# Attention written out and prepared two halves ahead, its masks applied by GpSimd after the exponential

### Which function is being tuned?

```python
def sdpa(q, k, v, mask):
    scores = jnp.einsum('bhqd,bhkd->bhqk', q, k) / np.sqrt(HD).astype(np.float32)
    scores = jnp.where(mask, scores, jnp.float32(-1e+30))
    probs = jax.nn.softmax(scores, axis=-1)
    return jnp.einsum('bhqk,bhkd->bhqd', probs, v)
...
x = x + global_latent_attn(rmsnorm(x, norm1_w), g_wq, g_kv_down, g_k_up, g_v_up, g_wo)
x = x + local_gqa_attn(rmsnorm(x, norm2_w), l_wq, l_wk, l_wv, l_wo)
...
x = L0_attn_hidden
x = x + _layernorm(_L0_attn_ref(_layernorm(x, axis=-1), ...), axis=-1)
x = x + _layernorm(_L0_ffn_ref(_layernorm(x, axis=-1), ...), axis=-1)
```

### What was edited?

The loop over the batches is written out, in a fixed order of 16 items, and each item is spread over four halves: norm, transposes, projections and rope two halves ahead of its attention; the split into parts and the way through DRAM one half ahead, in units 1 to 3; then the attention; then the output projection, one half behind, in units 4 and 5. All three PSUM banks for this work are handed round in one computed order, and QS, KS and OT alternate by the half's number. TensorE no longer adds the masks. GpSimd makes masks of ones and zeros and multiplies them into the exponentials, in place, one instruction for each exponential, over the columns that a mask can touch; the product with the values waits for it. Three smaller things go along: the scale of the RMS norm goes into the values, the squares and the norm of q and k, in place of the tensor xn; the two DRAM writes of k are one for both parts; the tail of a batch has new places.

```diff
+ITEMS = ([(0, b) for b in range(3)] + [(1, 0)] + [(l, b - 2 * l) for b in range(3, B) for l in range(2)]
+         + [(1, B - 2), (1, B - 1)])
+NK = len(ITEMS)
+ITEM = {item: k for k, item in enumerate(ITEMS)}
+HALVES = range(-2, NK + 1)
+CHUNK0 = [sum(NCH[l] for l, _ in ITEMS[:k]) for k in range(NK + 1)]
+HRING, VRING, NPR = 5, 3, 3
...
+PARTS = (2, 0, 1)
+PARTS_AT = (1, 2, 3)
+OUT_AT = (4, 5)
+NORM0_AT = (0, 1, 2, 3)
+NORM1_AT = (6, 7)
+TURN_AT = 7
+PROJECT_AT = (8, 9, 11, 12)
+QK_AT = (14, 15)
+TAIL_EARLY = dict(stats=(0, 1, 2, 3, 5), f_turn=(6, 7), logits=9, picks=10, ranks=13, slots=14)
+TAIL_LATE = dict(stats=(6, 7, 8, 9, 10), f_turn=(11, 12), logits=13, picks=13, ranks=15, slots=15)
+TAIL_IN = {2 * b + 5: b for b in range(5)} | {14: 5, 15: 6, 16: 7}
+
+
+def tail_in(k):
+    return TAIL_IN.get(k)
+
+
+def tail_places(k):
+    return TAIL_LATE if k >= 14 else TAIL_EARLY
...
-        mask_b = [sb(f"mask_b{l}", [P, CONST[f"mask{l}"][1]], BF16) for l in range(2)]
+        keep = [sb(f"keep{l}", [P, CONST[f"mask{l}"][1]]) for l in range(2)]
...
+            def restack(k):
+
+                r = k % 2
+                if k >= 2:
+                    for n in two:
+                        sp.wait_ge(k_stacked[r][n], 16 * (k // 2))
+                    for g in range(KVH):
+                        sp.wait_ge(q_stacked[r][g], 16 * (k // 2))
+                for i, n in enumerate(PARTS):
+                    sp.wait_ge(hi_done, 3 * k + i + 1)
+                    sp.wait_ge(*freed(("parts", k, n)))
+                    if n < 2:
+                        for part in two:
+                            sp.dma_start(q_stack[r][n, part].rearrange("d h s -> h d s"), hl_q[:, n, part, :].bitcast(F32)
+                                         ).then_inc(unstacked[n], 16)
+                        continue
+                    for twin in range(2):
+                        sp.dma_start(k_stack[r][:, twin].rearrange("g d k s -> g d (k s)"),
+                                     hl_k[:, :, :].rearrange("p k s -> p (k s)").bitcast(F32)
+                                     ).then_inc(unstacked[n], 16)
+                if k >= 2:
+                    sp.wait_ge(exped, CHUNK0[k - 1])
+                sp.wait_ge(unstacked[2], UNSTACK[2] * (k + 1))
+                for n in two:
+                    ks = k_stack[r][n]
+                    sp.dma_start(KS[r][64 * n:64 * (n + 1), n::2, :].bitcast(F32),
+                                 bass.AP(ks.tensor, ks.offset, [[S, 4 * HD], [2 * 4 * HD * S, 2], [1, S]])
+                                 ).then_inc(k_stacked[r][n], 16)
+                for g in range(KVH):
+                    if g % 2 == 0:
+                        sp.wait_ge(unstacked[g // 2], UNSTACK[g // 2] * (k + 1))
+                    row = 64 * (g % 2)
+                    q = q_stack[r][g // 2, 0, 0, HPG * (g % 2)]
+                    sp.dma_start(QS[r][row:row + 64, g // 2, :].bitcast(F32),
+                                 bass.AP(q.tensor, q.offset, [[2 * HPG * S, 2 * HD], [0, 2], [1, HPG * S]])
+                                 ).then_inc(q_stacked[r][g], 16)
...
+                nc.gpsimd.tensor_scalar(keep[l][:, :], K(f"mask{l}"), 0.0, None, ALU.is_ge).then_inc(setup_g, 1)
+            pool.wait_ge(setup_g, VRING + 4)
+
+            def mask_unit(k, u):
+                l = ITEMS[k][0]
+                for n, (kt, h0, nh, per) in chunks_of(l, u):
+                    c, w, nb = CHUNK0[k] + n, width(l, kt), nh // per
+                    mw = CONST["mask1"][1] if l == 1 and w > P else P
+                    pool.wait_ge(exped, c + 1)
+                    p = spread(probs[:, c % 4, 0:1], [[512, nb], [w, per], [1, mw]])
+                    nc.gpsimd.tensor_tensor(p, p, spread(keep[l][:, 0:1], [[0, nb], [0, per], [1, mw]]), ALU.mult
+                                            ).then_inc(masked, 1)
+
+            def half(k):
+                tail, at = tail_in(k), tail_places(k)
+                for u in range(UNITS):
+                    if 0 <= k < NK:
+                        mask_unit(k, u)
+                    if k + 2 < NK and u in PROJECT_AT:
+                        t = PROJECT_AT.index(u)
+                        pool.wait_ge(*freed(("project", k + 2, t)))
                         nc.gpsimd.tensor_tensor(R[:, t, :], R[:, t, :], T2[:, t % 2, :], ALU.add
-                                                ).then_inc(rot_ready[l], 1)
+                                                ).then_inc(rot_ready, 1)
                 if tail is not None:
                     pool.wait_ge(slots_ready, tail + 1)
-                    alone(pool, passed_g)
                     for t in range(TT):
-                        for k in range(2):
-                            c = 2 * t + k
+                        for n in range(2):
+                            c = 2 * t + n
                             nc.gpsimd.indirect_dma_start(
                                 dram["xs"], bass.IndirectOffsetOnAxis(ap=slot_u[:, c:c + 1], axis=0),
                                 Ff[:, t, :], None).then_inc(scattered, 16)
-                    if not (isinstance(tail, int) and tail == B - 1):
-
-                        pool.wait_ge(scattered, 16 * 2 * TT * (tail + 1))
-                        pool.sem_inc(f_free, 1)
-
-            pool.sem_inc(f_free, 1)
-            program(pool, half, lambda l, b: None)
+
+            for k in HALVES:
+                half(k)
...
-                        mm(out, KS[l][:, g, kt * P:(kt + 1) * P], spread(q, [[S, per], [1, w]]),
-                           start=True, stop=False)
-                        out = spread(sc[:, 512 * (j // per):512 * (j // per) + 1], [[w, per], [1, mw]])
-                        last = mm(out, ident_b[:, :], spread(mask_b[l][:, 0:1], [[0, per], [1, mw]]),
-                                  start=False, stop=True)
+                        q = QS[r][:, g // 2, (h0 + j) * S + kt * P:(h0 + j) * S + kt * P + 1]
+                        last = mm(out, KS[r][:, g, kt * P:(kt + 1) * P], spread(q, [[S, per], [1, w]]),
+                                  start=True, stop=True)
                     last.then_inc(scored, 1)
...
+                pe.wait_ge(masked, CHUNK0[k] + mine[-1][0] + 1)
+                if kt == 0 and 4 * k + g > 0:
+                    pe.wait_ge(op_read, 4 * k + g)
...
+            def half(k):
+                tail, at = tail_in(k), tail_places(k)
                 for u in range(UNITS):
+                    if 0 <= k < NK:
+                        score_unit(k, u)
                         if u > 0:
+                            pv_unit(k, u - 1)
+                    if 0 <= k + 1 < NK and u in PARTS_AT:
+                        parts(k + 1, PARTS[PARTS_AT.index(u)])
+                    if 0 <= k - 1 < NK and u in OUT_AT:
+                        project_out(k - 1, OUT_AT.index(u))
+                    if k + 2 < NK and u == TURN_AT:
+                        for f in range(DH):
+                            turn(k + 2, f)
+                    if k + 2 < NK and u in PROJECT_AT:
+                        project(k + 2, PROJECT_AT.index(u))
                     if tail is not None:
                         if u in at["f_turn"]:
+                            turn_f(tail, at["f_turn"].index(u))
                         if u == at["logits"]:
+                            logits(tail)
                         if u == at["ranks"]:
+                            ranks(tail)
+                if 0 <= k < NK:
+                    pv_unit(k, UNITS - 1)
```

More of the change, by code:

```diff
@@ L348, in attend @@
         weights_v, weights_exp = sem("weights_v"), sem("weights_exp")
-        pads_ready, counts_ready, table_v = sem("pads_ready"), sem("counts_ready"), sem("table_v")
-        passed_s, passed_p, passed_v, passed_g = (sem(f"passed_{e}") for e in "spvg")
+        pads_ready, counts_ready = sem("pads_ready"), sem("counts_ready")
         block = ctx.enter_context(nc.Block())
[L354 to L410, removed]
+        BANK = bank_table()
@@ new lines, in filled, with freed, open_bank, done @@
+        def filled(key):
+            n, at = BANK[key]
+            return pr_full[n], at + 1
+        def freed(key):
+            n, at = BANK[key]
+            return pr_freed[n], at + 1
+        def open_bank(pe, key):
+            n, at = BANK[key]
+            if at > 0:
+                pe.wait_ge(pr_freed[n], at)
+            return PR[n]
+        def done(ins, key):
+            ins.then_inc(pr_full[BANK[key][0]], 1)
+        def release(ins, key):
+            ins.then_inc(pr_freed[BANK[key][0]], 1)
@@ L454, in half @@
                                  ).then_inc(xres_in, 16)
+                if 0 <= k + 1 < NK:
+                    restack(k + 1)
+                if k + 2 < NK and ITEMS[k + 2][0] == 0:
+                    b = ITEMS[k + 2][1]
+                    if b + 1 < B:
+                        sp.wait_ge(x_used, b + 1)
+                        load_x(b + 1)
+                if tail is not None:
```

(184 more changed lines are left out.)

660 lines of the change are left out of this document (235 added, 425 removed).

### What did one profiled run look like?

The page is one execution under the profiler, slowest core; times in us unless marked ns, Lnnn a source line. Parts: engine busy times, 40 slices in busy tenths (PEclk is TensorE's granted clock), DMA queues, the critical chain, the costliest instruction groups (busy, mean ns, idle before and its releaser), DMA issues. The chain is left out here.

```text
span 1634.5 us, 31622 instructions
## 1 busy us (share of the span) xinstructions
PE 1306.4 (80%) x9675; PEld 997.7 (61%) x9707; DVE 904.3 (55%) x2534; ACT 593.1 (36%) x1174; POOL 215.3 (13%) x222
## 2 busy tenths in 40 slices
PE   3577877687777967788785399999999999999940
PEld 2243433444434534354443399999999999999940
DVE  5234435546346364474655566657666675757536
ACT  1245443354343633445332223223323232323227
POOL 2000000200202102002021100011011011101004
PEclk9689988897888988898988599999999999999975
DMA  2442235523444245422543813030313213021026
GB/s 64 109 116 77 67 77 123 148 75 68 128 115 117 64 101 141 114 79 68 127 143 104 260 39 104 27 116 26 103 35 106 69 60 115 26 90 51 28 107 215
DMA packets 97566, 155.32 MB, mean 95 GB/s; under 512 B 9568, under 2 KB 68448, under 8 KB 93408
## 3 DMA queue, kind: packets, MB, share of 16 engines
q1 hardware_dynamic: 86752, 132.49, 29.7%
q0 software_dynamic: 6528, 17.90, 3.3%
q10 hardware_dynamic: 4224, 4.19, 0.8%
HBM read 99.93 MB, written 54.62 MB: 95 GB/s over the span
## 5 line engine op out<-in xcount | busy, mean ns | idle before, releaser
L589 PE MATMUL SC<-QS,KS 128*128 128x384 f32 (+1 forms) x576 | 274.1, 539 | 147.8 <-DMA QS<-q_stack 145.7
L731 ACT ACTIVATE probs<-SC 128x768 f32<-128x768 f32 (+1 forms) x320 | 260.7, 830 | 362.0 <-PE SC L592 359.2
L1267 PE MATMUL HB<-hx,hi 128*128 128x256 f32 x1152 | 327.7, 284 | 2.8 <-DVE lx L1383 2.8
L1267 PE MATMUL HB<-lx,hi 128*128 128x256 f32 x1152 | 324.2, 281 | 0.0
L1267 PE MATMUL HB<-hx,lo 128*128 128x256 f32 x1152 | 323.2, 281 | 0.0
L589 PEld LDWEIGHTS SC<-QS,KS 128*128 128x128 f32 x576 | 127.6, 222 | 216.3 <-issue 168.1
L1352 ACT ACTIVATE gate_s<-HB 128x256 f32<-128x256 f32 x288 | 108.0, 382 | 363.7 <-PE HB L1267 358.4
L1267 PEld LDWEIGHTS HB<-hx,hi 128*128 128x128 f32 x1152 | 218.3, 190 | 3.2 <-DVE lo L1369 3.2
L1267 PEld LDWEIGHTS HB<-hx,lo 128*128 128x128 f32 x1152 | 218.4, 190 | 0.0
L1267 PEld LDWEIGHTS HB<-lx,hi 128*128 128x128 f32 x1152 | 217.7, 189 | 0.0
L1413 DVE TENSOR_TENSOR prod<-gate_s,HB 128x256 f32<-128x256 f32 x288 | 120.8, 420 | 165.4 <-ACT gate_s L1352 125.4
(11 more groups left out here) (168 smaller groups left out, 1674.9 us busy)
## 6 DMA issues: line engine op xcount, KB each, us to landing
QS<-q_stack SPq DMA_DIRECT2D x64, 512.0 KB, 9.8
raw_w<-in_w SPq DMA_DIRECT2D x96, 256.0 KB, 3.3
xg<-xs SPq DMA_DIRECT2D x38, 258.0 KB, 2.6
q_stack<-hi_q SPq DMA_DIRECT2D x32, 256.0 KB
q_stack<-lo_q SPq DMA_DIRECT2D x32, 256.0 KB
KS<-k_stack SPq DMA_DIRECT2D x32, 256.0 KB, 7.5
got<-ys SPq DMA_DIRECT2D x8, 1024.0 KB, 7.7
Xin<-in_x SPq DMA_DIRECT2D x8, 512.0 KB, 13.5
```

Source lines behind the costliest of these rows:

```text
L589: mm(out, KS[l][:, g, kt * P:(kt + 1) * P], spread(q, [[S, per], [1, w]]), start=True, stop=False)
L731: nc.scalar.activation(spread(probs[:, n % 4, 0:1], [[512, nb], [1, cols]]), spread(SC[n % 2][:, 0:1], [[512, nb], [1, cols]]), ACT.Exp, s ...
L1267: last = mm(out, w[:, a, c], x[:, s, a, :], start=(a == 0 and p == 0), stop=(a == DH - 1 and p == 2))
```

### How long did it take before?

| | |
|---|---|
| time, median of 3 | 1640.24 us (1634.86 to 1643.47) |
| the profiled execution: its time, its span | 1636.32 us, 1634.5 us |
| TensorE busy | 1306.4 us (80%) |
| VectorE, ScalarE, GpSimd busy | 904.3 (55%), 593.1 (36%), 215.3 us (13%) |
| attention by window, 60 to 905 us | TensorE busy 652 of 845 us |
| experts, 1000 to 1550 us | TensorE busy 548.4 of 550 us |

### What was predicted before the run?

Only the attention, some 845 us, could change, with TensorE's order (652 us busy) setting the pace. Terms: -145 - 90 + 50 + 50 = -135 us, so 1505 us; 8 times in 10 between 1440 and 1600 us.

### What happened to the run time?

The edit cost 2.4% of the run time.

The changed kernel takes 1681.17 us (1675.91 to 1682.04), against 1641.86 us for the kernel before on the same chip: ratio 1.0235, interval 1.0189 to 1.0281. It is 2.35% slower. The forecast was 1505 us, 8.3% faster.

The account below looks back on a forecast made before the run.

Parts of the forecast that it names:

- The wait for q's way through DRAM goes, -145 us: First scores of a half wait 145.7 us for q from DRAM; splitting parts in units 1 to 3 removes it: -145 us.
- The mask additions go, -90 us: TensorE's 576 mask additions show 182.5 us, overlapped; at half a pair's pace, 0.16 us each, dropping them gives -90 us.
- GpSimd's load, 26 to 39 us in a half with rope additions and scatters: Attention: products of 27 or 22 us a half, rope additions 3.5 us, tail's scatters 8 us, against TensorE's about 35 us.
- What this load costs, +50 us in the light units: Light units of layer 1 hold 1.2 us of TensorE work against 1.8 us of mask, so TensorE waits: +50 us.
- The scatters stand ahead of the next mask, 7 us in each of seven halves, +50 us: On GpSimd, a tail's eight scatters precede the next half's first mask, 7 us in each of seven halves: +50 us.
- The rival, products at half the pace: GpSimd's strided, broadcast product runs at half the plain pace; kernel ends near 1760 us; with its like, one chance in eight.

### Why was the prediction wrong?

The main cause: masking by GpSimd costs far more than it saves. With the new order kept and the masks added by TensorE again, the kernel takes 1452.6 us, 11.4% faster than before; with GpSimd's products it takes 1681.2 us. So the change holds a gain of 187 us and a loss of 229 us, and the loss is the larger.

- **The wait for q's way through DRAM goes, -145 us: right, and too small.** The wait fell from 145.7 to 11.3 us, and the order of the halves by itself, with the masks left on TensorE, gave 187 us (in that kernel the wait was 10.3 us). In the middle of the attention the granted clock rose from 0.85 to 0.98 with it, and TensorE's busy time for the same matmuls fell from 1306.4 to 1265.8 us. These 41 us and the 135 us of the wait are most of the 187 us; the forecast had nothing for the clock.
- **The mask additions go, -90 us: too large.** In the new order, without any mask, the kernel takes 1412.5 us and with TensorE's 1452.6 us: 40 us. The row showed 182.5 us of busy time; the forecast halved it by the distance of two starts. TensorE's busy time in fact fell by 70 us without the masks, and some 30 us of that came back as idle time: where TensorE also waits for others, less time in its list is not less time in all.
- **GpSimd's load, 26 to 39 us in a half with rope additions and scatters: right.** The forecast's sum for the products is 392 us, and they took 392.5 us.
- **What this load costs, +50 us in the light units: the step that failed.** The forecast set GpSimd's time for a unit beside TensorE's (1.8 against 1.2 us) and charged the surplus, as if each engine only had its own load to carry. All in all the products cost 269 us (1681.2 - 1412.5), where it had 100 with the scatters. Three things make it up. (1) Latency: TensorE issues the scores of a unit, then waits for the product of the unit before, and scores, exponential (0.8 us) and product (1.8 us) take 3.4 us one after another. With no mask applied, and GpSimd making products of its mask tile into a spare tile that nobody waits for, the kernel took 1526.5 us, so the wait is worth at most 155 us; this holds the scatters too, and the real products' greater length. With the value product two units behind the scores instead of one, the changed kernel took 1560.6 us, 121 us less, with TensorE's waits for products down from 227 to 84 us. (2) GpSimd's reads, which hold up VectorE and by it ScalarE and TensorE: with spare writes of the same length in place of those spare products it took 1450.7 us, so the reads are worth 76 us, good to some 10 us. (3) What is left, 38 us over the kernel without masks, comes of GpSimd being busy and writing at all; what in it costs the time stays open. All three hold a share of the clock: of the 269 us, 81 us are longer busy time of TensorE for the same matmuls, at a granted clock of 0.79 in the middle of the attention against 0.97.
- **The scatters stand ahead of the next mask, 7 us in each of seven halves, +50 us: right as a wait.** TensorE waited 49 us for the first product behind the scatters, at six places and not seven: 6.7 to 6.9 us at four of them, 10.3 and 11.9 us at two, so the sum is partly luck. No run took the scatters away, so what they cost the kernel wasn't measured.
- **The rival, products at half the pace: did not occur.** They ran at the pace of the plain ones, 1830 ns for 768 columns. Its price was overstated as well: it set 113 us on GpSimd for a pair of halves against 97 us now, but in the trace of before most pairs take 104 to 107 us. The other side came by a way that it did not name: GpSimd's pace was as forecast, and VectorE's was not. An operation of VectorE with both inputs in SBUF went from 425 to 916 ns on average, one with an input in PSUM stayed at 487 ns.

The Trainium skill has this as a rule (SBUF — State Buffer, "Who interferes with whom"): a VectorE instruction with two SBUF inputs contends with a GpSimd instruction that reads SBUF, not with one that only writes it. The traces agree on both halves: 916 ns beside reading products, 426 ns beside writes. The rows before could not show this cost, since GpSimd was busy there for 106 of 845 us; the rule would have named it.

The loss is not bound to the new order: the old one with GpSimd's products took 1791.3 us, 150 us more than with TensorE's masks (1641.4 us on the same chip), and TensorE waited 218 us for products there.

### What carries over to other kernels?

Before work is moved to an idle engine, ask what waits for its result, and count the chain of all engines between two instructions of the one that sets the pace, not each engine's share: here an engine busy for 56% of the stage (225 of 400 us) held the leader up for 227 us. A step on GpSimd in the middle of a ring needs distance (a deeper ring with its consumer one unit later gave 121 us), and if it reads SBUF it slows VectorE operations with both inputs in SBUF that are not in the same chain at all. When a change has several parts, price and test them apart: here one part was worth -187 us and the other +229 us.

### What did the runs show of the hardware?

- A VectorE instruction can be held for several GpSimd instructions in a row: one of 0.42 us took 10.21 us, until eight back-to-back products had ended; two others of the same tile took 5.80 and 7.07 us. The Trainium skill (SBUF — State Buffer, "Who interferes with whom") says, of VectorE's two-port mode, that whoever issues first has the shared ports for its whole instruction and the other blocks. Here an operation with two SBUF inputs was held over the following instructions as well.
- GpSimd's writes alone leave the two-input operation on the tile both at 426 ns (464 ns at most) but slow VectorE's tensor_scalar on 256 fp32 columns, SBUF to SBUF, from 408 ns (no masks at all) to 743 and 835 ns on average. The same section of the Trainium skill gives a possible reason: tensor_scalar can enter a two-port mode, which contends with GpSimd. The trace shows the durations, not the mode.
- TensorE's granted clock went with how its work was packed. Over 200 to 600 us it was 0.98 where TensorE was busy for 375 of the 400 us (new order, masks on TensorE), 0.85 with 307 us (the kernel before), 0.79 with 286 us (the changed kernel) and 0.76 with 255 us (the old order with GpSimd's products); these are means of stretches at its two levels, 2.4 and 1.2 GHz. A wait can thus cost more than its own length: the matmuls of the changed kernel were busy for 1276.4 us, the same matmuls without masks and products for 1195.3 us.
- A GpSimd product of 768 columns took 1830 ns with the exponentials as one input and 1507 ns with the small mask tile read for both inputs and a spare tile written. The cause wasn't looked for.
